# Sketch matmuls of one head each, on the lower and the upper half of the rows by turns

**Trace summary.** How to read it: one execution, slowest core, us unless ns; L and a number is a source line. 1 busy time by engine, 2 the same in 40 slices (tenths; PEclk the granted TensorE clock), 3 DMA queues, 4 the chain that set the end, 5 groups by cost and what they waited for, 6 DMA issues and landing times. The chain is left out here.

```text
span 2767.4 us, 46594 instructions
## 1 busy us (share of the span) xinstructions
PE 2544.4 (92%) x13418; PEld 2133.8 (77%) x13418; DVE 1726.2 (62%) x4108; ACT 1059.4 (38%) x2000; POOL 1163.6 (42%) x1423
## 2 busy tenths in 40 slices
PE   6999999999999999949799976999786999999998
PEld 5888888888888888837588865888664787877776
DVE  4554545545455454436455654555557999999997
ACT  2233232332323223224344433444335555555553
POOL 2443344433434334327222273222466555555551
PEclk9999999999999999969899988999897999999999
DMA  4223221132222322156677765777555343444431
GB/s 141 60 60 97 74 67 59 59 102 68 67 59 63 100 71 62 45 136 102 201 237 240 225 134 129 241 239 237 154 93 151 117 137 120 125 129 130 124 122 53
DMA packets 147023, 334.18 MB, mean 121 GB/s; under 512 B 61816, under 2 KB 61880, under 8 KB 144192
## 3 DMA queue, kind: packets, MB, share of 16 engines
q1 hardware_dynamic: 107264, 302.24, 35.9%
q0 software_dynamic: 39680, 31.02, 6.4%
HBM read 153.69 MB, written 179.25 MB: 120 GB/s over the span
## 5 line engine op out<-in xcount | busy, mean ns | idle before, releaser
L558 DVE SCALAR_TENSOR_TENSOR a_ztl<-a_ring,a_zb,a_zth 128x500 fp32r<-128x500 f32 x160 | 116.4, 737 | 348.1 <-ACT a_zth L471 348.1
L87 PE MATMUL l_pp<-w_self_h,l_hth 128*125 128x512 f32 x640 | 267.2, 418 | 0.5 <-DVE l_htl L870 0.3
L89 PE MATMUL a_ring<-a_xth,a_w_lo 128*128 128x500 f32 x640 | 254.1, 397 | 0.0
L89 PE MATMUL l_pp<-w_self_h,l_htl 128*125 128x512 f32 x640 | 253.9, 397 | 0.0
L88 PE MATMUL l_pp<-w_self_l,l_hth 128*125 128x512 f32 x640 | 253.2, 396 | 0.0
L87 PE MATMUL a_ring<-a_xth,a_w_hi 128*128 128x500 f32 x640 | 249.3, 390 | 4.2 <-issue 4.2
L88 PE MATMUL a_ring<-a_xtl,a_w_hi 128*128 128x500 f32 x640 | 249.1, 389 | 0.0
L875 DVE TENSOR_TENSOR l_pout<-l_pp,bias 125x512 f32<-125x512 f32 x160 | 110.6, 691 | 214.9 <-PE l_pp L89 214.9
L493 ACT ACTIVATE a_gz<-a_ring 125x256 f32<-125x256 f32 x320 | 122.2, 382 | 302.8 <-PE a_ring L89 302.5
L887 ACT ACTIVATE l_h<-l_pin,l_rnorm 125x512 f32<-125x512 f32 x160 | 115.8, 724 | 263.1 <-POOL l_rnorm L850 263.1
L848 POOL TENSOR_SCALAR l_floor<-l_ss 125x1 f32<-125x1 f32 x160 | 38.2, 239 | 395.3 <-DVE l_junk L862 395.3
(11 more groups left out here) (232 smaller groups left out, 7563.1 us busy)
## 6 DMA issues: line engine op xcount, KB each, us to landing
l_pin<-kept_p SPq DMA_DIRECT2D x80, 448.0 KB
kept_h<-l_h SPq DMA_DIRECT2D x80, 448.0 KB
kept_p<-l_pout SPq DMA_DIRECT2D x80, 448.0 KB
a_x<-in_x SPq DMA_DIRECT2D x20, 896.0 KB
kept_h<-a_xn SPq DMA_DIRECT2D x40, 448.0 KB
kept_p<-a_pout SPq DMA_DIRECT2D x40, 448.0 KB
kept_phi_q<-a_phq SPq DMA_DIRECT2D x40, 448.0 KB
d_pin<-kept_p SPq DMA_DIRECT2D x40, 448.0 KB
```

Source lines behind the costliest of these rows:

```text
L87: pe.matmul(out, a_hi, b_hi, start=first, stop=False)
L89: return pe.matmul(out, a_lo, b_hi, start=False, stop=last)
L558: dve.scalar_tensor_tensor(zt[1][:, m, :], ring[m][:, 0:GT], zb[:, i, m:m + 1], zt[0][:, m, :].bitcast(F32), ALU.add, ALU.subtract).then_i ...
```

**Starting point.**

| | before |
|---|---|
| time, median of 3 | 2764.35 us (2761.99 to 2769.81) |
| time of the profiled execution | 2769.09 us |
| span of the profiled execution | 2767.4 us |
| TensorE matmul busy | 2544.4 us, 92% |
| TensorE weight load busy | 2133.8 us, 77% |
| VectorE busy | 1726.2 us, 62% |
| ScalarE busy | 1059.4 us, 38% |
| GpSimd busy | 1163.6 us, 42% |
| mean granted TensorE clock | 0.966 |

**Task.**

```python
def _sketch_p4(z, G1, G2):
    inv_sqrt_r = 1.0 / np.sqrt(R).astype(np.float32)
    half = inv_sqrt_r * (z @ G1 * (z @ G2))
    return half * half
...
q = split(x @ Wq + bq)          # (b, 8 heads, s, 64)
k = split(x @ Wk + bk)
phi_q = _sketch_p4(q, qG1, qG2)
phi_k = _sketch_p4(k, kG1, kG2)
kv = jnp.einsum('bhsr,bhsd->bhrd', phi_k, v)
ksum = phi_k.sum(axis=2)
```

**Patch.** Each matmul of 128 rows and 256 columns becomes two of 64 rows and 128 columns: the even head on rows 0 to 63, the odd head on rows 64 to 127, issued by turns. The even heads' results go to one bank of a tile and the odd heads' to the other, where before a bank held two chunks. G is kept twice, on the lower and the upper rows, without zeros. Before a tile TensorE waits for the later of its two banks. ScalarE and VectorE read and write the same amounts in another order.

```diff
--- before.py
+++ after.py
@@ -218,8 +218,8 @@
         wt = Weights(w, [arg["L0_mix_Wk"], arg["L0_gnn_W_self"][0], arg["L0_mix_Wq"]],
                      [gam[:, 0:1], 1.0, gam[:, 2:3]])
         WK, WS, WQ = 0, 1, 2
-        g_raw = w.sb("g_raw", [P, 2, 2 * P])
-        g_hi, g_lo = w.sb("g_hi", [P, 2, 2 * P], F32R), w.sb("g_lo", [P, 2, 2 * P], F32R)
+        g_raw = w.sb("g_raw", [P, 2, P])
+        g_hi, g_lo = w.sb("g_hi", [P, 2, P], F32R), w.sb("g_lo", [P, 2, P], F32R)
         x, xn = w.sb("x", [PT, J, D]), w.sb("xn", [PT, J, D])
         xs = [w.sb(f"xs{i}", [PT, J, D], F32R) for i in "hl"]
         xt = [w.sb(f"xt{i}", [P, C, GT], F32R) for i in "hl"]
@@ -241,7 +241,7 @@
         ring = [w.ps(f"ring{i}") for i in range(4)]
 
         k_full, p1_full, sk_full, q_full, t_full = (w.sem(n) for n in ("k_full", "p1_full", "sk_full", "q_full", "t_full"))
-        small_in, g_zero, g_in, g_hi_done, g_lo_done = w.sem("small_in"), w.sem("g_zero"), w.sem("g_in"), w.sem("g_hi_done"), w.sem("g_lo_done")
+        small_in, g_in, g_hi_done, g_lo_done = w.sem("small_in"), w.sem("g_in"), w.sem("g_hi_done"), w.sem("g_lo_done")
         zb_done, kacc_zero = w.sem("zb_done"), w.sem("kacc_zero")
         x_in, stats, aggr, var_done, rstd_done, xn_done = (w.sem(n) for n in ("x_in", "stats", "aggr", "var_done", "rstd_done", "xn_done"))
         xs_hi, xs_lo, t_hi, t_done, k_hi, k_done, q_hi, q_done = (w.sem(n) for n in (
@@ -298,11 +298,10 @@
             for i, name in enumerate(("bk", "bq")):
                 sp.dma_start(zb_raw[:, i, :], arg["L0_mix_" + name].rearrange("(c p) -> p c", p=P)).then_inc(small_in, 16)
             wt.load(sp, 1, 2)
-            sp.wait_ge(g_zero, 1)
             for i, z in enumerate("kq"):
                 for m in range(2):
                     for d in range(2):
-                        sp.dma_start(g_raw[d * R:(d + 1) * R, i, m * P + d * R:m * P + (d + 1) * R],
+                        sp.dma_start(g_raw[d * R:(d + 1) * R, i, m * R:(m + 1) * R],
                                      arg[f"L0_mix_{z}G{m + 1}"]).then_inc(g_in, 16)
 
             sp.dma_start(k.drow[0:PT, 0:E].bitcast(I32), arg["dst"].rearrange("(o e) -> o e", o=1).partition_broadcast(PT)).then_inc(edges_in, 16)
@@ -343,7 +342,6 @@
 
         @block.gpsimd
         def _(pool):
-            pool.memset(g_raw[:, :, :], 0.0).then_inc(g_zero, 1)
             pool.memset(no_dst[:, :], -1.0).then_inc(filled, 1)
             pool.memset(k.kacc[:, :], 0.0).then_inc(kacc_zero, 1)
             pool.wait_ge(kacc_zero, 1)
@@ -409,14 +407,16 @@
 
             def sketch(g, job, i):
                 for j in range(J):
-                    for b in range(2):
-                        n = (2 * j + b) % 4
-                        wait_emptied(pe, g, job + 2 * j + b)
-                        for a in range(2):
-                            c = 2 * b + a
-                            mm = three(pe, ring[n][0:PT, a * 2 * P:(a + 1) * 2 * P], zt[0][:, c, j * PT:(j + 1) * PT],
-                                       zt[1][:, c, j * PT:(j + 1) * PT], g_hi[:, i, :], g_lo[:, i, :], True, True)
-                        mm.then_inc(sk_full, 1)
+                    tile = slice(j * PT, (j + 1) * PT)
+                    wait_emptied(pe, g, job + 2 * j + 1)
+                    for c in range(C):
+                        for which, of, first, last in ((0, g_hi, True, False), (0, g_lo, False, False), (1, g_hi, False, True)):
+                            for b in range(2):
+                                rows = slice(b * R, (b + 1) * R)
+                                mm = pe.matmul(ring[(2 * j + b) % 4][0:PT, c * P:(c + 1) * P], zt[which][rows, c, tile], of[rows, i, :],
+                                               start=first, stop=last)
+                                if last and c == C - 1:
+                                    mm.then_inc(sk_full, 1)
 
             def body(g):
                 pe.wait_ge(t_done, J * (g + 1))
@@ -490,8 +490,8 @@
                         act.wait_ge(sk_full, 2 * sketch_at(g, q, j) + b + 1)
 
                         need(act, half_done, 2 * sketch_at(g, q, j) + b - 1)
-                        act.activation(gz[:, b, :].rearrange("p (a r) -> p a r", a=2),
-                                       ring[n][0:PT, :].rearrange("p (a m r) -> p a m r", a=2, m=2)[:, :, 0, :],
+                        act.activation(gz[:, b, :].rearrange("p (c r) -> p c r", c=C),
+                                       ring[n][0:PT, :].rearrange("p (c m r) -> p c m r", c=C, m=2)[:, :, 0, :],
                                        ACT.Copy).then_inc(gz_done, 1)
                     if j:
                         square(j - 1)
@@ -567,9 +567,9 @@
                         if b == 0:
 
                             need(dve, phi_done, at - 1)
-                        dve.tensor_tensor(half[:, j % 2, b * 2 * P:(b + 1) * 2 * P].rearrange("p (a r) -> p a r", a=2),
-                                          ring[n][0:PT, :].rearrange("p (a m r) -> p a m r", a=2, m=2)[:, :, 1, :],
-                                          gz[:, b, :].rearrange("p (a r) -> p a r", a=2), ALU.mult).then_inc(half_done, 1)
+                        dve.tensor_tensor(half[:, j % 2, :].rearrange("p (c b r) -> p c b r", c=C, b=2)[:, :, b, :],
+                                          ring[n][0:PT, :].rearrange("p (c m r) -> p c m r", c=C, m=2)[:, :, 1, :],
+                                          gz[:, b, :].rearrange("p (c r) -> p c r", c=C), ALU.mult).then_inc(half_done, 1)
 
             def rank_edges(g):
                 d, low, half_row = k.edge_dst[:, bass.ds(g, 1)], k.edge_low[:, bass.ds(g, 1)], E // 2
```

**After the run.** New time over old: 1.0111, so slower.

| | before | after |
|---|---|---|
| time, median of 4 | 2763.18 us (2761.99 to 2769.81) | 2797.14 us (2786.34 to 2803.06) |
| time of the profiled execution | 2769.09 us | 2791.73 us |
| span | 2767.4 us | 2790.0 us |
| matmuls | 13418 | 15338 |
| mean granted TensorE clock | 0.966 | 0.962 |

The medians of the table stand 34 us apart; the estimate of the ratio is 1.0111, with a 95% interval of 1.0092 to 1.0129, which is about 31 us. The kernel became slower, where 12 us of gain were forecast. The loss lies in the first pass. From the start of its first projection matmul to the start of its last sketch matmul the profiled executions took 1157.5 us before (25.42 to 1182.92) and 1185.9 us after (25.71 to 1211.65), 28.4 us more.

The account below looks back on a forecast made before the run. TensorE was taken to bound the first pass, with ScalarE and VectorE close behind. Against 14 us saved by pairs stood perhaps 4 us of bank waits; about 12 us of gain was taken as likeliest, giving 2752 us, range 2722 to 2900.

Parts of the forecast that it names:

- the price of a short matmul with its own load: First-pass sketches: matmuls of 126 columns follow each other every 0.11 us, set by the weight load, not the columns.
- let a pair cost as much as one: First-pass sketches: if a pair on opposite row halves goes side by side, a sketch costs 48 x 0.11 = 5.3 us.
- forecast 0.35: Each first-pass sketch: 5.3 us instead of 5.65, at most 0.35 us less; 40 sketches save 14 us.
- both banks of a tile now fill together and TensorE waits for both to be empty, perhaps 0.1 us a sketch, 4 us: First-pass sketch tiles: a loss set against the gain, TensorE waiting for two empty banks, perhaps 4 us in all.
- The rival with 2960 us: First-pass sketches: loads and matmuls go one after another, 4.9 us more a sketch, 196 us; chance of slower 0.40.
- 14 us of gain less 4: First-pass sketches: pairs side by side save 14 us in 40 sketches; waiting for both banks costs perhaps 4 us.
- ScalarE and VectorE stop the gain at 1 us a sketch: First-pass sketches: if a pair's loads go faster still, these followers cap the gain at about 1 us each, 40 us in all.

**Why the prediction was wrong.**

- **The cause of the outcome.** The change made the kernel slower by about 31 us (ratio 1.0111). The half-row matmuls themselves gained 0.42 us a sketch, 17 us in 40 sketches; more was lost around them. The main loss is a wait: half rows by turns fill both banks of a tile together, and TensorE then waits until VectorE has emptied both. At the head of each query sketch, where VectorE is still emptying the transposes, this took 0.58 us more in each of 19 groups, 11 us; at the third of a sketch's four tiles, which takes the banks of the first again, it took 0.33 us in a key and 0.25 in a query sketch, another 11 us. The steps between whole and half rows cost some 10 us, falls of the clock 9 us and the first group 3 us in the profiled execution: 27 of its 28.4 us. With the wait for both banks alone put into the old kernel it took 2768.31 us against 2756.09 (ratio 1.0046), and with the transposes moved ahead, so that the wait at the head vanished, the changed kernel stood at 1.0016 instead of 1.0111 (the old kernel with the same move at 0.9981).
- **Right: the pace of a short matmul, and that opposite halves overlap.** The forecast took 0.11 us as the price of a short matmul with its own load, and let a pair cost as much as one. Pairs followed each other every 0.109 us, and with the turns taken out (all even heads of a tile first, then all odd heads) a single half-row matmul also took 0.11 us. The gain of 48 pairs over 48 old matmuls was 0.42 us a sketch, forecast 0.35. That it is the weight load that sets this pace fits, since 126, 128 and 256 columns all cost 0.11 to 0.118 us, but no run changed the load alone. The Trainium skill, "TensorEngine Tiling (Array Packing)", Key Properties, states that different tiles can load and multiply in parallel; the trace agrees, at 0.109 us a pair.
- **The step that failed: "both banks of a tile now fill together and TensorE waits for both to be empty, perhaps 0.1 us a sketch, 4 us".** The mechanism was named and its size guessed, not read. The trace of before had its larger place: the transposes started at 603.06 us, the query sketch at 605.05, with TensorE released by VectorE's emptying of the first of four banks, 0.61 us each. Waiting for the second adds one such piece, 0.58 us measured. The stop at the third tile, 0.33 us in a key sketch and 0.25 in a query sketch, comes from the two banks filling together: with the wait for both put into the old kernel, where one bank fills after the other, it did not appear. That is 11 + 11, about 22 us, not 4.
- **Left out: the steps between whole and half rows.** TensorE lost 0.14 us going in and 0.19 going out of a key sketch, 0.33 us against the 0.42 gained; in a query sketch it lost the 0.19 going out, and the step in went by during the wait. The Trainium skill, "TensorEngine Tiling (Array Packing)", Key Properties, states that a change of tiling mode drains TensorE; the lost time fits this, though the trace does not show a drain as such. With steps and third-tile stops left, half rows cost 0.45 us more a group than whole rows even without the wait at the head (57.54 us against 57.09, both with the transposes moved), 11 us between the medians (2762.37 and 2751.02 us).
- **Left out: the clock.** In two profiled executions of the changed kernel the granted clock fell to half for 10 us behind the first group, twice in one and once in the other, each time in a query sketch, 4.6 us apiece. Before each fall TensorE had gone through the transposes, the 0.7 us wait and part of a sketch of half-row pairs; the other groups did the same without a fall. With the wait and whole rows, and with half rows and neither the wait nor the transposes just ahead, no fall showed behind the first group (one profiled execution each, 19 groups). At 3 falls in 38 groups, 19 groups without one can be chance, so what brings the falls stays open. With the turns taken out, so that mostly one half of the rows works at a time, the clock fell twice in each group, once for each sketch, and the kernel took 3047.56 us.
- **The rival with 2960 us** (loads and matmuls one after another whatever their rows, 10.6 us a sketch) did not hold, and not even for the kernel without turns: there matmuls overlapped wherever the two halves met, which at full clock gives 7.5 us a sketch, and most of its loss is the clock. So the kernel became slower, but not by the road for which the forecast had kept a chance.
- **Sums of the forecast that do not come out.** Its terms, 14 us of gain less 4, give 10 and not 12. That ScalarE and VectorE stop the gain at 1 us a sketch is not what its rows give: four tiles of 1.38 us on ScalarE are 5.5 us, 0.13 less than 5.65. Neither changes the outcome.
- **Also open:** the first group took 3.0 us more after the change in one execution and 2.2 in another. All three profiles of half rows by turns had the clock at half for 13.7 us in one stretch there, the kernel before for 10.2. But first groups differ by several us between kernels that share the same start, so no cause is given.

**What to carry to other kernels.**

Packing two half-row matmuls side by side need not halve the time: where each short matmul brings its own load, a pair cost 0.109 us and the one wide matmul that it replaced 0.118, so price a short matmul from rows with loads of their own before counting columns. A change that lets two buffers fill together also makes their producer wait for both: look in the trace of before at who empties them and how long after one the next comes free, and put other work (here half of the accumulated products) between. Count the entries and exits of half-row stretches, since each entry cost 0.14 us and each exit 0.19; longer stretches would have fewer of them, which no run tried.

**What the runs showed of the hardware.**

- A 64-row, 128-column fp32r matmul with its own load of 125 columns cost 0.11 us alone and 0.109 us in a pair on opposite halves; at half the granted clock 0.21 us in both forms. Without turns, three matmuls of each half still went side by side wherever a run on one half followed a run on the other, and 12 of them took 0.93 us.
- Going from whole-row to half-row matmuls cost 0.14 us and going back 0.19 us.
- With half-row matmuls without turns TensorE was busy for 1297.89 of 1300 us, and still its mean granted clock was 0.85: it fell from 2.4 to 1.2 GHz in the midst of sketches whose matmuls followed each other without a gap. The Trainium skill, "TensorE: Matmul & The Clock Gate", HAM oscillation, lays such falls to waits between bursts of matmuls; here the measurement differs, as the falls came in stretches without waits.
